# Quantising the last feed-forward weights in the expert stage instead of in the second attention

### Which function is being tuned?

```python
x = x + xattn_0(layernorm(x), ctx)
x = x + moe_0(layernorm(x))
x = x + xattn_1(layernorm(x), ctx)
x = x + ffn_1(layernorm(x))

def _weight_fake_quant(w):                       # w_gate, w_up: 704 x 256; w_down: 256 x 704
    scale = jnp.max(jnp.abs(w), axis=1, keepdims=True) / QMAX
    return jnp.clip(_ste_round(w / scale), -QMAX - 1.0, QMAX) * scale

def ffn_1(x):
    xq = _act_fake_quant(x, clip_x[0])
    gate = xq @ _weight_fake_quant(w_gate).T
    up = xq @ _weight_fake_quant(w_up).T
    h = _act_fake_quant(jax.nn.silu(gate) * up, clip_down[0])
    return h @ _weight_fake_quant(w_down).T
```

### What was edited?

The loads, maxima, scales, rounding, widening and stores go from attention 1 into the expert stage, where they use places that are dead by then: the shared expert's weights in `W_all` hold gate and up, and the buffer of scattered rows holds the down weights. Attention 1 keeps only the transposed fetches, in its steps 8 and 9. In the expert stage 12 routed steps are unrolled in place of 2 (for SP, of 4).

```diff
 def attention_second: sync
-            run([(0, load)], {1: [load_params], 2: [load_late], 8: [load_weights], 19: [turn_row], 27: [store_weights],
-                              29: [turn_weights]})
+            run([(0, load)], {1: [load_params], 2: [load_late], 8: [turn_row], 9: [turn_weights]})
...
 def attention_second: scalar
-                {13: [sigmoid], 18: [round_weights(jobs[0:3])], 19: [round_weights(jobs[3:6])],
-                 20: [round_weights(jobs[6:9])], 21: [round_weights(jobs[9:12])], 22: [round_weights(jobs[12:13])],
-                 23: [round_weights(jobs[13:14])]})
+                {13: [sigmoid]})
...
 def attention_second: gpsimd
-                {4: [mask_low(0)], 11: [mask_low(1)], 19: [mask_low(2)], 27: [mask_low(3)],
-                 22: [widen_weights(0)], 24: [widen_weights(1)], 26: [widen_weights(2)]})
+                {4: [mask_low(0)], 11: [mask_low(1)], 19: [mask_low(2)], 27: [mask_low(3)]})
...
 def attention_second: vector
-                {1: [masks_first], 12: [weight_maxima(0)], 14: [weight_maxima(1), sigmoid], 15: [weight_maxima(2)],
-                 16: [weight_scales], 17: [weight_inverses], 10: [mask_high(1)], 18: [mask_high(2)], 26: [mask_high(3)]})
+                {1: [masks_first], 14: [sigmoid], 10: [mask_high(1)], 18: [mask_high(2)], 26: [mask_high(3)]})
...
 def experts
+        PEELED = 12
-            peeled(SHARED, SHARED + 2)
-            four_steps(eng, SHARED + 2, NTILE, step)
+            peeled(SHARED, SHARED + PEELED)
+            four_steps(eng, SHARED + PEELED, NTILE, step)
...
 def experts: sync
+            def load_ffn():
+                sp.wait_ge(y_ready, SHARED)
+                for g in range(2):
+                    sp.dma_start(gu[g]["raw"][:, 0:IC - 1, :], d["wgu"][g][0:(IC - 1) * P, :].rearrange("(c p) h -> p c h", p=P)
+                                 ).then_inc(f_loaded, 16)
+                    sp.dma_start(gu[g]["raw"][0:TAIL, IC - 1, :], d["wgu"][g][(IC - 1) * P:INTER, :]).then_inc(f_loaded, 16)
+                sp.dma_start(down_raw, d["wd"].rearrange("(m p) i -> p m i", p=P)).then_inc(f_loaded, 16)
+                sp.dma_start(clip[:, :], d["clip"]).then_inc(f_loaded, 16)
-            for t in range(SHARED, SHARED + 4):
+            for t in range(SHARED, SHARED + PEELED):
                 both(t, t % 4)
+                if t == SHARED + 3:
+                    load_second_inputs()
+                if t == SHARED + 5:
+                    load_ffn()
+            four_steps(sp, SHARED + PEELED, NTILE, both)
+            store_ffn()
...
 def experts: scalar
                           FIRST: lambda: act.wait_ge(table_ready, 1),
+                          SHARED + 10: round_gate_up(0), SHARED + 11: round_gate_up(1), SHARED + 12: round_down})
...
 def experts: vector
+            def maxima(g):
+                def body():
+                    dve.wait_ge(f_loaded, 96)
+                    nc.vector.tensor_reduce(srow[:, g, 0:IC - 1], gu[g]["raw"][:, 0:IC - 1, :], AX_X, ALU.max,
+                                            apply_absolute_value=True).then_inc(f_chain, 1)
+                    nc.vector.tensor_reduce(srow[0:TAIL, g, IC - 1:IC], gu[g]["raw"][0:TAIL, IC - 1:IC, :], AX_X, ALU.max,
+                                            apply_absolute_value=True).then_inc(f_chain, 1)
+                return body
...
+            expert_steps(dve, [(2, split), (2, weights_low), (3, output)], {0: choose, 1: scale_b1, 3: place_first, 4: place_second,
+                          SHARED + 5: maxima(0), SHARED + 6: maxima(1), SHARED + 7: maxima_down, SHARED + 8: scales,
+                          SHARED + 9: inverses})
```

More of the change, by code:

```diff
@@ L1058, in prepare_second @@
         "k32": sb("k32", [P, DC, B * KEYS]), "k16": sb("k16", [P, 2, DC, B * KEYS], F16),
[L1059 to L1063, removed]
     }
     names = ("kv_ready high_done low_done hi_masked lo_masked cleared v_done loaded late_loaded "
-             "w_loaded w_chain w_scaled w_round w_wide w_stored w_turned row_ready sig_ready")
+             "w_turned row_ready sig_ready")
     s = {n: sem(n) for n in names.split()}
@@ L1154, in load_late @@
                 sp.dma_start(bo_row[:, :], d["bo"]).then_inc(ps_["late_loaded"], 16)
[L1156 to L1173, removed]
             def turn_weights():
-                sp.wait_ge(ps_["w_stored"], 80)
                 for g in range(2):
@@ L1180, in turn_row @@
             def turn_row():
[L1182 to L1186, removed]
                 sp.dma_start(drow[:, :], d["dsc"][0:1, :].to_broadcast([P, D])).then_inc(ps_["row_ready"], 16)
-            run([(0, load)], {1: [load_params], 2: [load_late], 8: [load_weights], 19: [turn_row], 27: [store_weights],
-                              29: [turn_weights]})
-            sp.wait_ge(ps_["row_ready"], 48)
+            run([(0, load)], {1: [load_params], 2: [load_late], 8: [turn_row], 9: [turn_weights]})
+            sp.wait_ge(ps_["row_ready"], 16)
             sp.wait_ge(ps_["w_turned"], 48)
@@ L1312, in _ @@
             nc.scalar.activation(pr["k16"][:, 0, :, :], pr["k32"][:, :, :], ACT.Copy).then_inc(ps_["high_done"], 1)
[L1314 to L1326, removed]
             def sigmoid():
-                act.wait_ge(ps_["w_loaded"], 96)
-                nc.scalar.activation(cs[:, 2:4], pr["clip"][:, :], ACT.Exp, scale=-1.0).then_inc(ps_["sig_ready"], 1)
+                nc.scalar.activation(cs[:, 2:4], env["clip"][:, :], ACT.Exp, scale=-1.0).then_inc(ps_["sig_ready"], 1)
             def minus_mean(nmean, rstd, shift, ready, done, used):
@@ L1393, in _ @@
             nc.gpsimd.memset(VD[:, :, :, :], 0.0).then_inc(ps_["cleared"], 1)
-            nc.gpsimd.memset(pr["wdint"][:, :, INTER:IC * P], 0.0)
             def mask_low(b):
@@ L1403, in body @@
                                                 ).then_inc(ps_["lo_masked"], 1)
[L1404 to L1415, removed]
                 return body
@@ L1494, in masks_first @@
                 mask_high(0)()
[L1495 to L1519, removed]
             def sigmoid():
@@ L1659, in experts, with dead @@
         cnt = sb("cnt", [1, ROUTED])
+        def dead(words):
+            return {"raw": words[:, 0:IC * D].rearrange("p (c h) -> p c h", h=D),
+                    "int8": words[:, IC * D:IC * D + IC * D // 4].bitcast(I8).rearrange("p (c h) -> p c h", h=D),
+                    "wide": words[:, 0:IC * D // 2].bitcast(BF16).rearrange("p (c h) -> p c h", h=D)}
+        gu = [dead(W_all[:, n:n + 2, :, :].rearrange("p n h c -> p (n h c)").bitcast(F32)) for n in (0, 2 * NE)]
+        words = rows[:, :, :].rearrange("p k c -> p (k c)").bitcast(F32)
+        down_raw = words[:, 0:DC * INTER].rearrange("p (m i) -> p m i", m=DC)
+        down_int8 = words[:, DC * INTER:DC * INTER + DC * INTER // 4].bitcast(I8).rearrange("p (m i) -> p m i", m=DC)
+        down_wide = words[:, 0:DC * IC * P // 2].bitcast(BF16).rearrange("p (m i) -> p m i", m=DC)
+        srow, dsc, sinv, clip = (env[n] for n in ("srow", "dsc", "sinv", "clip"))
+        f_loaded, f_chain, f_scaled, f_round, f_wide, f_stored = (sem(n) for n in (
+            "f_loaded", "f_chain", "f_scaled", "f_round", "f_wide", "f_stored"))
+        PEELED = 12
         psH = [pb(f"psH{k}", [P, 512]) for k in range(4)]
@@ L1739, in _, with load_second_inputs, store_ffn @@
             LAG = 4
+            def load_second_inputs():
+                for k in range(2):
+                    sp.wait_ge(w_lo[k], SHARED)
+                load_second(sp, d, env)
+            def load_ffn():
[6 more added lines that the diff above has]
+                sp.dma_start(clip[:, :], d["clip"]).then_inc(f_loaded, 16)
+            def store_ffn():
+                sp.wait_ge(f_wide, 7)
+                for g in range(2):
+                    sp.dma_start(d["wi"][g][0:(IC - 1) * P, :].rearrange("(c p) h -> p c h", p=P),
+                                 gu[g]["wide"][:, 0:IC - 1, :]).then_inc(f_stored, 16)
+                    sp.dma_start(d["wi"][g][(IC - 1) * P:INTER, :], gu[g]["wide"][0:TAIL, IC - 1, :]).then_inc(f_stored, 16)
+                sp.dma_start(d["wdi"].rearrange("(m p) i -> p m i", p=P), down_wide).then_inc(f_stored, 16)
+                for m in range(DC):
+                    sp.dma_start(d["dsc"][0:1, m * P:(m + 1) * P].rearrange("o p -> p o"), dsc[:, m:m + 1]
+                                 ).then_inc(f_stored, 16)
             def both(t, four):
@@ L1762, in _ @@
                 sp.wait_ge(scattered[k], NT * 16)
-            for t in range(SHARED, SHARED + 4):
+            for t in range(SHARED, SHARED + PEELED):
                 both(t, t % 4)
-            for k in range(2):
-                sp.wait_ge(w_lo[k], SHARED)
-            load_second(sp, d, env)
-            four_steps(sp, SHARED + 4, NTILE, both)
+                if t == SHARED + 3:
[4 more added lines that the diff above has]
+            store_ffn()
             for t in range(NTILE, NTILE + LAG):
@@ L1773, in _ @@
```

(48 more changed lines are left out.)

### What does the profiler show before the change?

The page is one execution under the profiler, slowest core; times in us unless marked ns, Lnnn a source line. Parts: engine busy times, 40 slices in busy tenths (PEclk is TensorE's granted clock), DMA queues, the critical chain, the costliest instruction groups (busy, mean ns, idle before and its releaser), DMA issues. The chain is left out here.

```text
span 1196.6 us, 30461 instructions
## 1 busy us (share of the span) xinstructions
PE 1045.4 (87%) x9431; PEld 876.7 (73%) x9437; DVE 801.0 (67%) x1923; ACT 573.8 (48%) x1328; POOL 447.1 (37%) x554
## 2 busy tenths in 40 slices
PE   5778888589999899999999999996498998995957
PEld 4556666478888788888888888885387888982324
DVE  3699999487676545544454554444689898855958
ACT  1756667257676433333333333331244654545974
POOL 1467777306656200000000000002865687613757
PEclk9899999799999999999999999999599999997979
DMA  4245554538888442222112222203442426100004
GB/s 159 81 143 170 170 169 130 160 104 254 237 250 242 140 90 53 53 53 52 41 46 53 53 53 53 53 26 108 118 132 69 79 81 145 56 1 1 1 1 141
DMA packets 141374, 120.21 MB, mean 100 GB/s; under 512 B 73184, under 2 KB 129760, under 8 KB 141168
## 3 DMA queue, kind: packets, MB, share of 16 engines
q1 hardware_dynamic: 133104, 95.53, 29.2%
q0 software_dynamic: 7472, 22.20, 5.9%
q10 hardware_dynamic: 720, 1.47, 0.3%
HBM read 56.90 MB, written 46.73 MB: 87 GB/s over the span
## 5 line engine op out<-in xcount | busy, mean ns | idle before, releaser
L1860 ACT ACTIVATE e_h<-e_psH,e_b 128x256 f32<-128x256 f32 x440 | 182.9, 471 | 322.8 <-PE e_psH L1817 225.6
L1817 PE MATMUL e_psH<-eT,W_all 128*128 128x256 f16 x2640 | 301.8, 275 | 15.1 <-PEq L527 6.1
L1833 PE MATMUL e_psY<-W_all,e_h 128*128 (+1 forms) x2640 | 297.0, 273 | 0.0
L1817 PEld LDWEIGHTS e_psH<-eT,W_all 128*128 (+1 forms) x2640 | 260.0, 99 | 48.2 <-issue 12.6
L1833 PEld LDWEIGHTS e_psY<-W_all,e_h 128*128 128x128 f16 x2640 | 258.3, 98 | 29.9
L1392 POOL MEMSET a_top<- 128x256 f32 x1 | 0.3, 312 | 425.6 <-POOLq L1617 425.6
L1968 DVE TENSOR_TENSOR e_h<-e_h 128x512 f16<-128x512 f32 x220 | 152.8, 694 | 7.6
L1966 DVE CAST e_h<-e_h 128x512 f16<-128x512 f32 x220 | 95.1, 432 | 75.7 <-ACT e_h L1860 72.6
L1977 DVE SCALAR_TENSOR_TENSOR e_y_out<-e_psY,e_b 128x256 f32<-128x256 f32 x110 | 41.5, 418 | 132.2 <-PE e_psY L1833 130.6
L1423 POOL DMA_INDIRECT a_y_exp<-y_dram,pos x64 | 62.7, 980 | 62.5 <-DVE xall L1535 52.2
L1794 POOL DMA_INDIRECT xs_dram<-e_rows,e_idx x64 | 74.1, 1157 | 26.4 <-issue 17.1
(11 more groups left out here) (225 smaller groups left out, 1786.5 us busy)
## 6 DMA issues: line engine op xcount, KB each, us to landing
stage<-in_w SPq DMA_DIRECT2D x36, 512.0 KB, 4.2
y_dram<-e_y_out SPq DMA_DIRECT2D x55, 256.0 KB, 2.2
xs_dram<-zero SPq DMA_DIRECT2D x32, 312.0 KB
a_x_in<-in_x SPq DMA_DIRECT2D x32, 128.0 KB, 2.0
a_x_res<-in_x SPq DMA_DIRECT2D x32, 128.0 KB, 2.2
x_dram<-a_x_out SPq DMA_DIRECT2D x32, 128.0 KB, 3.1
xs_dram<-a_xs SPq DMA_DIRECT2D x32, 128.0 KB, 1.7
e_rows<-xs_dram POOLq DMA_DIRECT2D x8, 512.0 KB, 5.2
```

The lines of the kernel that those rows point to most:

```text
L1817: last = nc.tensor.matmul(psH[u][:, k * SLOT:(k + 1) * SLOT], flatW[:, bass.ds(e * 4096 + ((m * 2 + wh) * 1024 + f * P), P)], xT[:, four, ...
L1833: last = nc.tensor.matmul(psY[par][:, r * D:(r + 1) * D], h16[:, par, hh, f * SLOT + r * P:f * SLOT + (r + 1) * P], flatW[:, bass.ds(e * 4 ...
L1860: nc.scalar.activation(h32[:, u % 2, k * SLOT:(k + 1) * SLOT], psH[u][:, k * SLOT:(k + 1) * SLOT], ACT.Relu, bias=b1[:, bass.ds(e * FC + 2 ...
```

### What were the times without the change?

| | |
|---|---|
| median of 3 runs | 1206.51 us (1203.2 to 1209.85) |
| the profiled execution | 1198.22 us |
| its span | 1196.6 us |
| PE busy | 1045.4 us (87%) |
| DVE busy | 801.0 us (67%) |
| ACT busy | 573.8 us (48%) |
| POOL busy | 447.1 us (37%) |

### What was predicted before the run?

DVE was taken to bound attention 1 and PE the routed experts; 7 us gained less 3 to 4 us lost made some 4 us faster, 1202.5 us, with a range of 1195 to 1209 us.

### Did it help?

The kernel needs nearly the same time, 0.43% more.

The changed kernel takes 1210.14 us (median of 20 runs, 1205.0 to 1215.11) and the kernel before 1204.75 us (median of 20, 1198.43 to 1209.85). The ratio is 1.0043, with a 95% interval of 1.0026 to 1.0061: slower by 5.4 us, small and clear of zero. The profiled executions are 1209.0 us with a span of 1207.3 us after and 1198.22 us with a span of 1196.6 us before, 10.7 us apart. The trace of before is thus of one of its faster executions, and part of what the two traces differ by is chance. The experiments have to say which part.

What follows compares the result with a forecast made beforehand.

Steps and rivals of the forecast that it cites:

- 7 us off in attention 1: Attention 1: maxima 5.4 us plus small scale and reciprocal operations and gaps 1.5 us leave DVE, about 7 us off.
- 3 to 4 us in the expert stage: Routed experts: PE stalls 2 to 3 us on DVE's late result, plus perhaps 1 us for what follows.
- DVE sets the pace in attention 1: Attention 1: DVE is busy 18 us of every 20, other engines have room, so work leaving DVE leaves the time.
- its maxima there are worth 7 us: Attention 1: maxima alone 3.0 + 1.6 + 0.8 = 5.4 us; about 7 us only with small operations and gaps, 1.5 us.
- DVE's wait for the loads would stall PE for 2 to 3 us: Routed experts: PE wants its next result about 13 us after a `down` ends, gets it after 15 or 16.
- 1 us for what follows: Routed experts, after PE's stall: perhaps 1 us more lost.
- The transposed fetches in steps 8 and 9 of attention 1: Attention 1: they replace the loads that filled the DMA engines there and should cost no more.
- the work taken from ACT and POOL gave nothing: Attention 1: rounding on ACT, widening on POOL and stores leave engines with room, giving nothing or up to 1 us.
- The steps of the count: Routed experts: 11 us to landing, 1.9 us of maxima, 2 us of next split and relu, before PE's next result.
- the other parts are free: Routed experts and attention 1: maxima fit DVE's free half, rounding fits ACT's idle time, transposed fetches cost no more.
- Rounding falls into ACT's idle two thirds: Routed experts: rounding in lumps of 3 us fits ACT's idle time.
- strongest way to the other side: Routed experts: late loads and several steps in a row stall PE by 12 us; with 7 us gained, 1212 us.

### Why was the prediction wrong?

The forecast was 4 us faster, 1202.5 us from a first median of 1206.51 us, as 7 us off in attention 1 less 3 to 4 us in the expert stage. Measured were 5.4 us slower, 1210.14 us, with a ratio of 1.0043 (1.0026 to 1.0061).

**The main cause of the outcome is the unrolling of PE's twelve routed steps, a part of the change that the prediction left out.** Unrolled steps are written out one after the other in place of a loop. With PE put back into its loop and all else left as changed, the kernel took 1202.83 us in place of 1210.14 us: 7.3 us, and with that it was faster than before (0.9972, 0.9948 to 0.9995). The kernel before with PE's unrolling alone was slower by 0.29% (0.09 to 0.50%), with all engines' by 0.53% (0.33 to 0.73%); SP's alone, and ACT's and DVE's alone, came out even. The loss lies in the shared expert's part, ahead of the unrolled steps. There the DMA engines are filled by the experts' weights, the transposed inputs and the scattering, and a chain of load, scaling and splitting sets when the routed part can start. In the four traces with PE unrolled its first routed matmul came between 415.0 and 418.6 us, in the six without between 405.1 and 413.5 us (middle values 417.7 and 410.2 us). The hardware queue took 2.43 to 2.55% of the DMA engines' time for a megabyte in place of 2.16 to 2.31%, and the packets that part the two groups are those of 256 bytes of the transposed fetches, with a mean of 34 to 36 ns in place of 27 to 32 ns. That PE's code is the cause is shown by its removal; how it reaches the DMAs is not.

**That DVE sets the pace in attention 1, and that its maxima there are worth 7 us: right, as far as the traces show.** The stage took 6.6 us less, 201.2 us in place of 207.8 us from the first to the last exponential, and DVE was busy for 7.5 us less with eleven instructions fewer, 5.4 us of it the maxima. In 150 us of the stage DVE waited for only 0.7 us before. With both costs of the expert stage taken out the whole kernel was 5.9 us faster than before (0.9951, 0.9926 to 0.9977). The transposed fetches in steps 8 and 9 of attention 1 cost nothing that can be seen, as forecast. That the work taken from ACT and POOL gave nothing fits the 6.6 us, but no run took it away by itself.

**That DVE's wait for the loads would stall PE for 2 to 3 us, and 1 us for what follows: right in kind, too small.** DVE waited 11.7 us for the raw weights before its first maximum in the expert stage. With the loads issued one step earlier the kernel took 1204.29 us, 5.85 us less (3.7 us by the ratios to the kernel before, 1.0043 and 1.0012, each good to 0.2%). The steps of the count were good. The loads landed 11.3 us after the first issue (11 us forecast), and PE's gap was 3.57 us (2 to 3 us forecast). What was mis-sized is what follows the gap: the granted clock fell to 0.52, the next 24 matmuls took 5.30 us in place of 2.79 us, and that nearly doubled the price to about 6 us. The trace of before already had the price of a gap: its first `up` of the routed part, after a gap of 3.50 us, took 7.08 us in place of 5.40 us.

**That the other parts are free: wrong.** "Rounding falls into ACT's idle two thirds" held, as PE has no gap while ACT rounds. The step that failed is the silent one, that 12 unrolled steps in place of 2 change no time. On the Trainium skill's page "Runtime: NRT & Kernel Launch", section "Instruction fetch mechanics", instructions are streamed in blocks of 16 KiB, the cost of crossing one is mostly hidden, and full unrolling is preferred to runtime control flow. The block size agrees with the profile: 0.93 MB in 57 packets are 16.3 KB each. The unrolled steps also run without a gap of their own: with all engines unrolled it took 420.5 us from the first routed matmul to attention 1, with PE alone unrolled 419.2 us, and 419.3 us in the trace of before. As a rule for the whole kernel the preference doesn't hold here. The measurement decides, and it puts 7.3 us on PE's unrolling, uncertain by 3 to 4 us.

In numbers: -6.6 us (attention 1), +5.9 us (the wait) and +7.3 us (PE's unrolling) make +6.6 us, and +5.4 us were measured, with an interval of 3.1 to 7.3 us. Nothing else is needed within what the runs can tell. The "strongest way to the other side" in the prediction, a longer stall by late loads and 1212 us, was near in time and wrong in cause.

### What carries over to other kernels?

When a change needs a place in a loop's steps on some engines, try it with only those engines unrolled: PE took no part in the moved work, and its copy of the unrolling cost about as much as the move gained (7.3 and 6.6 us). Issue a load that an in-order queue will wait for early enough that it has landed when that queue comes to it; here the loads took 11.3 us to land, and issuing them one step of 10.5 us earlier was worth 4 to 6 us in the changed kernel. And count a gap on a full PE with what comes after it: a gap of 3.6 us cost 6.2 us, as the granted clock fell.

### What did the hardware show that was not expected?

Longer code on PE went with slower DMAs long before that code ran, in a stretch where no more instructions were fetched (10 packets of queue 8 in every trace). PE's further code, 12 more packets on queue 8 (0.93 in place of 0.74 MB), took 0.09 to 0.50% alone and 7.3 us within the changed kernel. The further code of ACT and DVE together, 4 more packets on queue 14 (0.30 in place of 0.27 MB), and that of SP, which adds no packet, took nothing that could be measured. Whether it is the length of the code, where it puts something in memory, or a phase between queues stays open: no run changed one of these alone.

The scatter of this kernel has a place. Among the six traces of kernels without PE's unrolling the first routed matmul varies by 8.4 us (405.1 to 413.5 us), and the first of the shared expert only by 1.5 us (230.2 to 231.7 us). The two extremes are the kernel before and the one with only the places of small tiles moved, which takes the same time (ratio 1.0000). So two single traces can differ by some 8 us in the stage where the DMA engines are full, with no difference between their kernels' medians.
